# Scatters divided otherwise over the stages, slots read back inside the first edge pass, half of the rows scaled on ScalarE

**Profiler page.** One profiled execution on the slowest core, in us unless ns is written; L12 is line 12 of the kernel. 1 busy time (PEld: TensorE's weight loads), 2 busy tenths in 40 slices (PEclk: granted clock), 3 DMA queues, 4 the chain that ended last, 5 costly groups with the idle time before them and its releaser, 6 DMA issues. The chain is left out here.

```text
span 7450.2 us, 108212 instructions
## 1 busy us (share of the span) xinstructions
PE 5217.2 (70%) x22262; PEld 3987.1 (54%) x22263; DVE 3936.1 (53%) x14853; ACT 2374.8 (32%) x7938; POOL 3649.7 (49%) x3691
## 2 busy tenths in 40 slices
PE   0101888399788835993888688718689997777698
PEld 0101666266466624772666466616256664666576
DVE  6801666533366551113888688771355544888622
ACT  0100222322222211221777477701411142444321
POOL 3576777577177707703777377600067701444200
PEclk9955777599777757996888788859789995555599
DMA  4104333100033424552334333400045510000000
GB/s 184 41 29 34 96 97 95 25 10 9 28 100 99 97 56 146 177 176 74 102 96 96 69 99 96 83 9 12 17 121 130 128 21 6 6 6 6 17 11 17
DMA packets 408085, 506.93 MB, mean 68 GB/s; under 512 B 219984, under 2 KB 314379, under 8 KB 406764
## 3 DMA queue, kind: packets, MB, share of 16 engines
q0 software_dynamic: 153856, 320.64, 18.5%
q1 hardware_dynamic: 245420, 169.04, 8.2%
q10 hardware_dynamic: 8640, 15.65, 0.6%
HBM read 432.25 MB, written 72.79 MB: 68 GB/s over the span
## 5 line engine op out<-in xcount | busy, mean ns | idle before, releaser
L694 POOL DMA_INDIRECT e_ROWS<-table,e_IDX x2080 | 2097.9, 1009 | 1154.5 <-ACT e_IDX L711 567.4
L779 PE MATMUL e_psO<-e_ROWS,e_S 128*128 128x257 f32 (+3 forms) x4160 | 1401.1, 468 | 89.9 <-DVE e_ROWS L867 85.3
L779 PEld LDWEIGHTS e_psO<-e_ROWS,e_S 128*128 128x128 f32 x4160 | 902.4, 250 | 189.3 <-issue 73.5
L811 PE MATMUL e_psS<-ident,e_S 128*128 128x128 f32 x2080 | 531.6, 347 | 561.0 <-DVE e_S L958 536.0
L717 ACT ACTIVATE e_ST<-e_psS 128x256 f32<-128x256 f32 x1040 | 396.8, 381 | 1245.8 <-PE e_psS L811 1243.5
L2197 POOL DMA_INDIRECT e_ROWS<-table,e_IDX x440 | 422.2, 959 | 635.4 <-ACT e_IDX L2214 515.0
L811 PEld LDWEIGHTS e_psS<-ident,e_S 128*128 128x128 f32 x2080 | 314.8, 176 | 740.5 <-DVE e_S L958 583.4
L750 ACT ACTIVATE e_VAL<-e_S,e_FAR 128x128 f32<-128x128 f32 x1520 | 507.9, 392 | 343.4 <-DVE e_FAR L943 339.1
L795 PEld LDWEIGHTS e_psZ<-e_NB,e_ST 128*128 128x128 f32 x2400 | 416.5, 246 | 265.3 <-issue 231.3
L1463 PE MATMUL m_psA<-XT,m_W 128*128 x1440 | 409.3, 442 | 193.6 <-DMA m_W<-in_fw 132.3
L795 PE MATMUL e_psZ<-e_NB,e_ST 128*128 128x2 f32 (+1 forms) x2400 | 439.1, 289 | 136.3 <-DVE e_NB L925 74.6
(11 more groups left out here) (412 smaller groups left out, 9664.6 us busy)
## 6 DMA issues: line engine op xcount, KB each, us to landing
m_W<-in_mW SPq DMA_DIRECT2D x64, 1024.0 KB, 5.6
e_ROWS<-table,e_IDX POOLq DMA_INDIRECT x2520
src_table<-os_fill ACTq DMA_DIRECT2D x20, 726.0 KB
e_FE<-src_table SPq DMA_DIRECT2D x220, 64.0 KB
src_rec<-in_attr SPq DMA_DIRECT2D x3, 3234.0 KB
rows<-pt_zeros SPq DMA_DIRECT2D x4, 2048.0 KB, 13.1
m_XR<-rows SPq DMA_DIRECT2D x32, 256.0 KB
results<-m_Y SPq DMA_DIRECT2D x32, 256.0 KB, 2.2
```

The lines of the kernel that those rows point to most:

```text
L694: pool.indirect_dma_start(out=ROWS[:, v, i, :], out_offset=None, in_=table, in_offset=bass.IndirectOffsetOnAxis(ap=IDX[:, v, i:i + 1], axi ...
L779: ins = pe.matmul(psO[:, v % 2, 0:tw], S[:, v, i, :], ROWS[:, v, i, :], start=(i == 0), stop=(i == G - 1))
L811: ins = pe.transpose(psS[:, v % 2, i * P:(i + 1) * P], S[:, v, i, :], k.ident[:])
```

**Old kernel.**

| | value |
|---|---|
| median of 3 runs | 7451.06 us |
| the profiled execution, its time | 7452.09 us |
| its span | 7450.2 us |
| busy PE / DVE / ACT / POOL | 5217.2 / 3936.1 / 2374.8 / 3649.7 us |
| granted TensorE clock, mean | 0.782 |
| stretch from the first scatter by source to the start of the separate scatter stage | 106 to 380 us |
| separate scatter stage | 380 to 668 us |
| read-back of the slots | 669 to 705 us |
| pass e0 | 706 to about 1320 us |

**Task.**

```python
s = alpha_src[src] + alpha_dst[dst]              # per edge and head
e = jnp.exp(-jax.nn.leaky_relu(s, ALPHA))
rowsum = jax.ops.segment_sum(e, src, num_segments=n_nodes)
hp = jax.ops.segment_sum(e[:, None] * h[dst], src, num_segments=n_nodes)
hp = hp / rowsum[:, None]
```

**Modification.** The 391 columns of scatters were divided as 12 (in the stage that places by source), 60 (placement by destination), 52 (router placement), 44 (first table) and 223 (a stage of their own); they are now divided as 10, 76, 67 and 238, and the stage of their own is gone. The read-back stage before `e0` is gone too: `e0` itself reads the slots in three pieces, of 8, 24 and 408 columns, starts its four lead-in groups after the first, and waits for all three ahead of its loop. In `e0` and `e2` VectorE scales only the first of a group's two row blocks; ScalarE scales the second, one activation per head.

```diff
--- before.py
+++ after.py
@@ -181,18 +181,6 @@
         for b in range(self.BATCHES):
             if sent[b]:
                 pool.wait_ge(self.scattered[b], 16 * sent[b])
-
-
-def scatter_edges(nc, tag, jobs):
-
-    with stage(nc, tag) as st:
-        scatters = [Scatter(st, f"job{n}", *job) for n, job in enumerate(jobs)]
-        block = st.block()
-
-        @block.gpsimd
-        def _(pool):
-            for scatter in scatters:
-                scatter.run(pool)
 
 
 def place_edges(nc, k, tag, seg, oth, attr, table, row, rec, tile_of, edges, jobs=(), own=0):
@@ -635,7 +623,7 @@
             act.wait_ge(finished, 1 + NT)
 
 
-def edge_pass(nc, k, tag, table, other, local, tile_of, near, acc, softmax=None, guard=False):
+def edge_pass(nc, k, tag, table, other, local, tile_of, near, acc, softmax=None, guard=False, slots=None):
 
 
 
@@ -646,6 +634,7 @@
     n_loop = tile_of.shape[1] // U - 1
     ahead = only_groups(n_loop * U)
     nr = na if softmax is None else 2 * na
+    shared = softmax is None
     with stage(nc, tag) as st:
         IDX = st.sb("IDX", [P, U, G], I32)
         ROWS = st.sb("ROWS", [P, U, G, tw])
@@ -657,9 +646,14 @@
         psZ = st.ps("psZ", [P, 2, 512])
         psO = st.ps("psO", [P, 2, 512])
         q = {s: st.sem(s) for s in ("idx_made", "sel", "sel_t", "sel_out", "rated", "added", "leaky", "weighed",
-                                    "guarded", "scaled", "summed", "kept")}
+                                    "guarded", "scaled", "half_scaled", "summed", "kept")}
         gathered = [[st.gather_sem(f"gathered{u}_{i}") for i in range(G)] for u in range(U)]
         cleared = st.sem("cleared")
+        if slots is not None:
+            pieces = [slice(0, U * G), slice(U * G, 4 * U * G), slice(4 * U * G, other.shape[1])]
+            meta = st.sb("meta", [P, other.shape[1], 2], I32)
+            meta_in = [st.sem(f"meta_in{p}") for p in range(len(pieces))]
+            noted = st.sem("noted")
         if softmax is not None:
             shift, base = softmax
             FAR = st.sb("FAR", [P, U, G, na])
@@ -683,6 +677,13 @@
         def zeta(v):
             return psZ[:, v % 2, 0:G * nr].rearrange("p (i a) -> p i a", a=nr)
 
+        if slots is not None:
+            @block.sync
+            def _(sp):
+                by_part = slots.rearrange("(p c) w -> p c w", p=P)
+                for p, piece in enumerate(pieces):
+                    sp.dma_start(meta[:, piece, :], by_part[:, piece, 0:2]).then_inc(meta_in[p], 16)
+
         @block.gpsimd
         def _(pool):
             def gather(it, j):
@@ -740,6 +741,15 @@
                     ins = act.activation(ROWS[:, v, i, 0:hd], ROWS[:, v, i, 0:hd], ACT.Copy, scale=ROWS[:, v, i, hd:tw])
                 ins.then_inc(q["scaled"], 1)
 
+            def scale_half(it, j):
+                g, v = it * U + j, j % U
+                act.wait_ge(q["guarded" if guard else "weighed"], 1 + g + 1)
+                for h in range(na):
+                    part = slice(h * f1, h * f1 + hd)
+                    ins = act.activation(ROWS[:, v, 1, part], ROWS[:, v, 1, part], ACT.Copy,
+                                         scale=ROWS[:, v, 1, h * f1 + hd:(h + 1) * f1])
+                ins.then_inc(q["half_scaled"], 1)
+
             def values(it, j):
                 g, v = it * U + j, j % U
                 act.wait_ge(q["far_made"], 1 + g + 1)
@@ -753,6 +763,8 @@
             def body(it, j):
                 if softmax is not None and na == 1:
                     ahead(scale_rows, it, j + 1)
+                if shared:
+                    ahead(scale_half, it, j + 1)
                 ahead(turn, it, j + 5)
                 if softmax is not None:
                     ahead(values, it, j + lead)
@@ -761,8 +773,12 @@
                     ahead(rescale, it, j + 3)
                 ahead(index, it, j + U)
 
+            if slots is not None:
+                act.wait_ge(noted, 1 + 2)
             for j in range(-U, 0):
                 body(0, j)
+            if slots is not None:
+                act.wait_ge(noted, 1 + 2 * len(pieces))
             with act.Fori(0, n_loop - 1) as it:
                 for j in range(U):
                     body(it, j)
@@ -774,6 +790,8 @@
             def add_up(it, j):
                 g, v = it * U + j, j % U
                 pe.wait_ge(q["scaled"], 1 + g + 1)
+                if shared:
+                    pe.wait_ge(q["half_scaled"], 1 + g + 1)
                 need(pe, q["kept"], it, j - 1)
                 for i in range(G):
                     ins = pe.matmul(psO[:, v % 2, 0:tw], S[:, v, i, :], ROWS[:, v, i, :],
@@ -863,8 +881,9 @@
 
                     dve.tensor_scalar(w, w, 0.0, None, ALU.max).then_inc(q["guarded"], 1)
                     dve.wait_ge(q["guarded"], 1 + g + 1)
-                r = ROWS[:, v, :, :].rearrange("p i (h f) -> p (i h) f", f=f1)
-                dve.tensor_tensor(r[:, :, 0:hd], r[:, :, 0:hd], r[:, :, hd:f1].broadcast_to([P, G * na, hd]),
+                here = 1 if shared else G
+                r = ROWS[:, v, 0:here, :].rearrange("p i (h f) -> p (i h) f", f=f1)
+                dve.tensor_tensor(r[:, :, 0:hd], r[:, :, 0:hd], r[:, :, hd:f1].broadcast_to([P, here * na, hd]),
                                   ALU.mult).then_inc(q["scaled"], 1)
 
 
@@ -990,10 +1009,23 @@
                 tiles4 = tile_ids(nc, mybir.EngineType.DVE, tile_of, 0)
             else:
                 tiles4 = [None] * U
+            def note(p):
+                dve.wait_ge(meta_in[p], 1 + 16)
+                dve.tensor_copy(other[:, pieces[p]], meta[:, pieces[p], 0]).then_inc(noted, 1)
+                dve.tensor_copy(local[:, pieces[p]], meta[:, pieces[p], 1].bitcast(F32)).then_inc(noted, 1)
+
+            if slots is not None:
+                note(0)
             if softmax is None:
                 dve.memset(acc, 0.0).then_inc(cleared, 1)
+            if slots is not None:
+                dve.wait_ge(noted, 1 + 2)
             for j in range(-U, 0):
                 body(0, j, None, tiles4[max(j + 4, 0)])
+            if slots is not None:
+                for p in range(1, len(pieces)):
+                    note(p)
+                dve.wait_ge(noted, 1 + 2 * len(pieces))
             if softmax is None:
                 dve.wait_ge(cleared, 1 + 1)
             def pair_of_tiles(g):
@@ -2609,7 +2641,7 @@
         table0 = nc.dram_tensor("table0", (NP, 260), F32, kind="Internal").ap()
         with nc.sbuf_tensor("near0", [P, NT, 4], F32) as near, ExitStack() as acc_at:
             with nc.sbuf_tensor("src_row", [pb, m], I32) as row, nc.sbuf_tensor("src_rec", [pb, m, rw], I32) as rec:
-                cuts = [12, 72, 124, 168, m]
+                cuts = [10, 86, 153, m]
 
                 def part(n):
                     return [(row[:], rec[:], src_table, edges, cuts[n], cuts[n + 1])]
@@ -2622,11 +2654,9 @@
                             r_edges, jobs=part(1))
                 make_table(nc, k, "t0", a["W0"], a["a0f"], a["a0n"], table0, near[:], guard=True,
                            jobs=part(2))
-                scatter_edges(nc, "os_rest", part(3))
-            read_slots(nc, "os_read", src_table, *S[0:2])
 
             acc = acc_at.enter_context(nc.sbuf_tensor("acc0", [P, NT, 260], F32))
-            edge_pass(nc, k, "e0", table0, *S, near[:], acc[:], guard=True)
+            edge_pass(nc, k, "e0", table0, *S, near[:], acc[:], guard=True, slots=src_table)
             d_cuts = [0, 36, 62, 68, m]
 
             def d_part(n):
```

**After the run.** Faster: a run takes 1.6% less time than it did.

| | before | after |
|---|---|---|
| median | 7446.06 us | 7328.62 us |
| ratio to before, 95% interval | | 0.9842 [0.9808, 0.9875] |
| profiled execution, its time / its span | 7452.09 / 7450.2 us | 7336.51 / 7334.7 us |
| mean granted TensorE clock | 0.782 | 0.793 |

(Four runs each now, so the median of before differs a little from the one above.) One of the four runs of the kernel after took 7579.73 us at a mean granted clock of 0.723, the other three 7320.18 to 7336.51 us, and the ratio leaves it out. The kernel is 117 us shorter; 84 us were forecast. One correction first: the groups run ten deep, not four. The constant that the text above gives as 4 is U = 10, so `e0` has ten lead-in groups, and its three pieces hold 20, 60 and 360 columns of the 440.

A forecast was written before the change was run, and what follows sets the result against it. GpSimd was taken as the path up to e0 and as setting e0's pace. Scatters 47, read-back 15 and passes 22 us sum to 84 us saved, giving 7367 us, range 7327 to 7407.

The forecast's parts named there:

- VectorE's long multiply holds up GpSimd's gathers: In e0, gathers average 1077 ns against 960 ns without VectorE's 693 ns multiply beside them; the difference is the multiply's delay.
- the scatters: Placement and table stages up to e0: 31 more scatters fit GpSimd's waits almost exactly, so scatters end 47 us earlier.
- the read-back: Start of e0: still some 33 us ahead of the loop, but four lead-in groups' gathers run under it, giving about 15 us.
- the two edge passes: e0 and e2: the halved multiply speeds GpSimd's gathers, counted as 22 us for both passes.
- halving the multiply gives back half: Gathers in e0 and e2: 0.12 us per group returned, 26 us over 220 groups, somewhat less in e2.
- discount for the low clock of TensorE: e0 and e2: TensorE, busy 529 of 635 us at clock 0.73, holds the gain back in low-clock stretches; 22 us counted.
- The counter-case: e0 and e2: ScalarE's four activations lengthen groups by 0.25 us, 110 us in all, about 7499 us; slower by over 0.5%: 0.03.

The follow-up runs named there:

- e0: Not a follow-up run: the first of the kernel's two changed edge passes; first to last sum 612.8 us before the change, 569.8 us after.
- e2: Not a follow-up run: the second of the kernel's two changed edge passes; first to last sum 590.2 us before the change, 565.1 us after.

**Why the prediction was right, and which of its terms were not.**

The direction was right, and so was one mechanism, that VectorE's long multiply holds up GpSimd's gathers. The total fell inside the range, 7328.6 us by a range that began at 7327, but that it did owes much to luck: the scatters and the read-back, forecast at 62 us together, gave 17.9 and 22.4 us when each was made alone, the two edge passes, forecast at 22 us, were 68 us shorter, and 18 us came from stages that the forecast left out.

**The passes were forecast at 22 us and gave 68.** The main cause of the measured gain is that the short multiply hardly holds up GpSimd's gathers, which set the pace of the two edge passes, e0 and e2. The mechanism was read rightly from the profile (1077 ns against 960 ns free), but the step "halving the multiply gives back half" was wrong: the excess over a free gather (948 ns before, 945 after) went from 129 to 20 ns in e0. The change to the scaling alone made e0 43.2 us and e2 26.2 us shorter and the kernel 79 us (ratio 0.9894). That it is the length of a single operation was shown by splitting VectorE's multiply into two halves with nothing moved to ScalarE: gathers of 985 ns, the passes 55.5 us shorter, though VectorE worked longer. And a multiply of the full length whose one input lies in PSUM holds up none (gathers of 960 ns, in another pass of the kernel before). The forecast also took a discount for the low clock of TensorE. With ten groups in flight, not the four it assumed, GpSimd was still nearly always the one that had no slack: with the scaling alone it was idle for other engines only 16 of 510 us.

**The scatters were forecast at 47 us and gave 15.5.** The forecast held that the two later placement stages (by destination and for the router) would take 31 more scatters in GpSimd's waits of 21.6 and 19.5 us at their ends. Two things were missed. Near its end each stage has a long operation of VectorE with two SBUF inputs, 6.14 and 4.57 us, and the scatter that meets it took 6.17 and 5.18 us in place of 0.96. And a stage whose last work is GpSimd's needs 9.3 and 10.3 us from its last scatter to the first work of the next, where before, with VectorE last, it was 1.9 and 3.5 us (231.71 to 233.62, 316.48 to 319.97). The waits were thus no room of 21.6 and 19.5 us. The stages spilled over by 27 us in all, less 1.3 us gained at the head; the division alone made the read-back begin 17.9 us earlier.

**The read-back was forecast at 15 us,** for four lead-in groups under it and some 33 us until e0's loop may start. There are ten such groups, and it took 43 us from the first read-back DMA to the last slots in SBUF (653.86 to 697.04) in place of 35 before; why it took longer was not separated. With the read-back alone the last sum of e0 came 22.4 us earlier. So the overlap was reasoned rightly, but the constant was misread and the read-back's length was put too low. In the full change the gain shows less: e0 is 569.8 us long, no shorter than with the scaling alone (569.6). Its loop ran at 2.62 us per group from 702.2 us to the last gather at 1250.3 us, where that of the scaling alone ran at 2.56 (737.1 to 1273.4 us), at a granted clock of 0.74 against 0.76, with GpSimd idle 39 us for ScalarE's indices and TensorE's sums in place of 16. So of the 35 us by which the loop began earlier, 12 were lost in it. That fits a pass in which TensorE has begun to limit; it was not isolated.

**Not forecast: 18 us between the passes,** in stages whose code is the same. The windows of the second table stage, of the kernel before and of the one after, both over the same 200 matmuls (PE busy first, the granted clock third from the end):

```profile
1945.00:2030.00 85.00, 76.84 (x200) 42.87 (x200) 17.83 (x72) 21.34 (x84) 0.00 (x0) 0.62 0.12 39
```

```profile
1883.00:1945.00 62.00, 51.60 (x200) 30.28 (x200) 18.38 (x74) 20.82 (x84) 0.77 (x1) 0.94 0.16 53
```

TensorE was granted 0.62 of full speed before, so mostly the low of its two levels (1.2 GHz), and 0.94 after, nearly always the high one (2.4 GHz); the stage's matmuls took 76.8 and 51.6 us. Both kernels come out of the same long matmul stage at a granted clock of 0.97 or more. Each of the three parts of the change, made alone, shortened this stretch too in its profiled run, by 21.6, 11.3 and 16.9 us (scaling, scatters, read-back); that is counted three times where the parts are added up (79 + 31 + 35 = 145 us) and once in the whole (117 us), and is of the size of the difference. With VectorE's multiply split in two it was only 4.9 us. From the first to the last of these 200 matmuls it was 79.2 us before at a granted clock of 0.62, 55.1 after (0.97), 55.7 with the scaling alone (0.95), 63.4 and 63.1 with the scatters and the read-back alone (0.82 each) and 72.1 with the multiply split (0.70): the lower the granted clock, the longer the stage, which is about the whole difference of this stretch in each of them. These are single profiled runs, and the times of the kernel before alone spread over 34 us. When the clock falls was not controlled in any run, so why the kernel before meets the low level there stays open.

**The counter-case,** that ScalarE's four activations would lengthen a group by 0.25 us, did not come: they take 337 ns each, overlapping, 1.06 us for four, beside VectorE's half and not behind it (in e2 there are only two of them), and ScalarE was idle 156 of 530 us ahead of them. They do make the way of one group longer, but with ten groups in flight TensorE's sums hardly waited for them: 1.1 us in 509 with the scaling alone.

**What to carry to other kernels.**

Where GpSimd's indirect DMAs set the pace, look at which of them run longer than the shortest, and at what VectorE does then: cutting one long operation with two SBUF inputs into short ones may give most of what moving the work away gives (here 55.5 of 69.4 us in the two passes), and one with an input in PSUM need not be touched. The idle time of an engine at the end of a stage is not all room for more work: subtract what the handover costs once that engine is the last, and the long operations it will meet. Read the constants of the pipeline's depth before counting what a lead-in hides.

**What the runs showed of the hardware.**

- An indirect DMA that started during an elementwise VectorE operation with two SBUF inputs ended 0.82 to 0.84 us after that operation, whether that was 0.43, 0.69 or 6.14 us long (257 of 257 behind the 0.69 us multiply; the first scatter of the kernel after, 1.18 us behind one of 6.14 us); a free one took 0.95 us. Between two such operations back to back it got through.
- A multiply just as long with one input in PSUM (55 of 55), the 0.43 us addition to the accumulator with one input in PSUM (21 of 21), and a 6.13 us reduction of one input held up none; nor, mostly, did a scan of 128x256 with two SBUF inputs (12 of 13 passed).
- From the last scatter of GpSimd to the first work of the next stage 3.5 to 10.3 us passed, the most (9.3 and 10.3 us) after the two placement stages of the changed kernel; from VectorE's last operation it was 1.9 and 3.5 us after the same two stages of the kernel before.
- An edit to one place in VectorE's code made an untouched pass 48 us shorter: VectorE idle 38.5 in place of 77.0 us at its 15 turns, and 73 in place of 142 instruction packets in the whole kernel.
